# Attention rounds of a four-layer graph kernel: three DVE operands moved to PSUM, the key's variance bank shared, and a new order of the stages

## The chip, the core and the metric

The kernel runs on one core of a Trainium2 chip. A core has five engines that the text names as the profile does: PE (matrix products and transposes), DVE (VectorE), ACT (ScalarE), POOL (GpSimd, which here issues the indirect DMAs that gather and scatter rows), and SP (SyncE, which issues plain DMAs). Each runs its own instruction stream in order; they meet only at semaphores. The metric is the device time of one execution in microseconds (us). The kernel before takes 5269.19 us, the median of three runs (5268.41 to 5274.34). Engines compute on SBUF (128 partitions of ordinary buffer) and on PSUM (eight banks of 128 x 512 float32 values, which PE writes; DVE and ACT can read and write them; POOL cannot).

## The reference

Four graph layers run over a table of 50,000 nodes with 128 features. The change touches the first, three rounds of edge attention over 25,000 edges that are sorted by destination. What one round computes, cut to what matters:

```python
def _ln(x, w, b):
    m = jnp.mean(x, axis=-1, keepdims=True)
    v = jnp.var(x, axis=-1, keepdims=True)
    return (x - m) * jax.lax.rsqrt(v + EPS) * w + b

def _graph_attention(x, src, dst, nin_w, nin_b, Wqkv):
    s = _ln(x, nin_w, nin_b)
    qkv = s @ Wqkv
    q, k, v = jnp.split(qkv, 3, axis=-1)          # ... reshaped to heads
    scale = G_DIM ** (-0.5)
    att = q[src] * k[dst] * scale                 # element by element
    mx = jax.ops.segment_max(att, dst, num_segments=N)
    e = jnp.exp(att - mx[dst])
    z = jax.ops.segment_sum(e, dst, num_segments=N)
    a = e / z[dst]
    rst = jax.ops.segment_sum(v[src] * a, dst, num_segments=N)
    return rst.reshape(N, G_DIM)

for _ in range(DEPTH):                            # DEPTH = 3
    x = _ln(h, norm_w, norm_b)
    x = _graph_attention(x, src, dst, nin_w, nin_b, Wqkv)
    y = _ln(x, no_w, no_b)
    y = jax.nn.gelu(y @ W1 + b1, approximate=False) @ W2 + b2
    h = y + h
```

## The kernel before

`attention_rounds` walks over the edges in 50 chunks of 512, in each of three rounds. A chunk is four tiles of 128 edges. POOL gathers, with eight indirect DMAs (L594), the source rows into `hs` (three buffers) and the destination rows into `hd` (six buffers); four more (L604, `scatter`) write the new rows of the last edge of each destination into the table of the next round. Between the two stand some 20 stages on DVE, 19 on ACT and 18 on PE. The softmax over the edges of one destination is made by three scans along the columns, since these edges are neighbours: a running maximum (`max_before`, L682), the running sum of the exponentials (`sum_e`, z, L704), and that of the weighed values (`sum_ve`, u, L709). Where a destination's first edge stands, an old sum is multiplied by the exponential of a very negative number. `inverse_z` on ACT makes 1/z by a logarithm and an exponential; `softmax_out` on DVE multiplies u by it. The result r is centred and its variance taken by two PE products into the bank `ps_r` (`centred`, `variance`), `rstd_3` on ACT makes the scale, `norm_3` on DVE applies it, and a hidden layer of four products up, four gelus and four products down follows (L908, L820, L918). `new_rows` (L726) adds the old rows.

The order of the work is written out by hand. Each engine has a list of pairs (lag, stage) that `run_slots` walks once in a slot: in slot s, a stage with lag l works on chunk s - l. Semaphores tie the engines together, so a slot takes as long as the slowest engine or loop of waits. A stage waits for its inputs and for the reader of a buffer that it overwrites; the waits stand at the head of each stage. An entry (None, v.drain) empties DVE's pipeline so that the next stage may read what the last one wrote. Between two rounds the pipeline runs empty, since the gathers of a round read the table that the round before has scattered.

In round 2 DVE has one more stage, `add_x` (L653), between the stages; three tables follow later that the change doesn't touch.

## Time and profile before

| | before |
|---|---|
| median of three runs | 5269.19 us (5268.41 to 5274.34) |
| the profiled execution | 5261.08 us, its span 5259.3 us |
| PE, DVE, ACT, POOL busy over the span | 3965.0, 4534.7, 3678.7, 3948.7 us |
| granted clock of TensorE over the span | 0.868 of full speed |
| attention rounds | from about 620 to 3230 us of the span |

A slice of the profile's page is 131 us. In the slices of the rounds DVE, PE and ACT are mostly at nine tenths and POOL at seven; in the slices in which a round ends all are lower. The DMA engines are at one or two tenths there. An instruction's start is given in us from the start of the span, and its duration behind it; "issue" is time for which the profile shows no wait. DVE's and ACT's instructions overlap: one starts about 0.1 us before the end of the one before it, unless a drain or a wait stands between.

### The profile page before, as it was taken

Reading aid. Unit: us, or ns where it says so; the run is one execution under the profiler, and the core shown is the slowest. Engines: PE = TensorE matmul, PEld = TensorE weight load, DVE = VectorE, ACT = ScalarE, POOL = GpSimd, SP = SyncE. Lnnn points to the kernel's source line nnn. Section 1 sums busy time; section 2 is a strip of 40 time slices with the busy share of each in tenths; the row PEclk is TensorE's granted clock in tenths of the full one; section 3 lists DMA queues with packets and bytes.
Section 4 is the critical chain, followed back from the end, with each engine's and each line's share of the span. In section 5 each row is a group of like instructions: output and inputs, shape, how many; then the busy total and the mean of one; then the engine's idle time right before and its main releaser. Section 6 shows DMA issues by size and latency. Waiting matters only on the chain. (4 is left out here: it accounts for less than half of the span.)

```text
span 5259.3 us, 63832 instructions
## 1 busy us (share of the span) xinstructions
PE 3965.0 (75%) x13484; PEld 2086.9 (40%) x13484; DVE 4534.7 (86%) x14999; ACT 3678.7 (70%) x7316; POOL 3948.7 (75%) x3508
## 2 busy tenths in 40 slices
PE   1111289999969999987999996776767599978887
PEld 1111144444424444433444443444444355545554
DVE  6999899999969999978999996988888799977665
ACT  2333288999969999987999997766666588853222
POOL 5989767777757777756777775777777677767777
PEclk6555599999989999998999998877777799988888
DMA  7999711111111111111222222444444566642222
GB/s 238 345 341 346 240 33 41 45 45 46 43 31 38 43 44 45 46 33 45 56 59 62 62 63 75 157 155 164 157 167 144 168 204 207 211 154 62 65 67 55
DMA packets 257699, 605.08 MB, mean 115 GB/s; under 512 B 73950, under 2 KB 79550, under 8 KB 257316
## 3 DMA queue, kind: packets, MB, share of 16 engines
q1 hardware_dynamic: 148516, 402.73, 21.7%
q0 software_dynamic: 108800, 198.28, 14.6%
q8 instruction: 114, 1.87, 0.1%
q14 instruction: 269, 2.20, 0.1%
HBM read 288.90 MB, written 336.59 MB: 119 GB/s over the span
## 5 line engine op out<-in xcount | busy, mean ns | idle before, releaser
L594 POOL DMA_INDIRECT rounds_hd<-h_table,all_dst_idx x600 | 654.4, 1091 | 182.8 <-issue 181.9
L594 POOL DMA_INDIRECT rounds_hs<-h_table,all_src_idx x600 | 618.3, 1031 | 193.9 <-issue 181.9
L908 PE MATMUL rounds_ps_hid<-rounds_n,all_w 128*128 128x512 f32 x1200 | 615.2, 616 | 16.3 <-ACT rounds_hid L820 12.5
L604 POOL DMA_INDIRECT h_table<-rounds_new,all_end_idx x400 | 426.2, 1065 | 218.0 <-issue 119.4
L918 PE MATMUL rounds_ps_y<-rounds_hid,all_w 128*128 128x512 f32 x1200 | 568.7, 597 | 0.1
L519 PE MATMUL start_ps_cnt<-all_ones_row,start_count 1*128 1x1 f32 x400 | 93.0, 350 | 480.6 <-DVE start_count L477 480.6
L407 POOL DMA_INDIRECT start_gx<-in_x,all_dst_idx x200 | 360.3, 1801 | 98.4 <-issue 53.4
L820 ACT ACTIVATE rounds_hid<-rounds_ps_hid,all_b 128x512 f32<-128x512 f32 x600 | 395.4, 686 | 27.9 <-PE rounds_ps_hid L908 13.0
L918 PEld LDWEIGHTS rounds_ps_y<-rounds_hid,all_w 128*128 128x128 f32 x1200 | 219.5, 190 | 304.8 <-issue 284.9
L604 POOL DMA_INDIRECT x_table<-rounds_new,all_end_idx x200 | 213.5, 1068 | 108.8 <-issue 60.3
L1370 POOL DMA_INDIRECT x_table<-layer_new,all_end_idx x200 | 222.0, 1110 | 90.5 <-issue 63.1
L908 PEld LDWEIGHTS rounds_ps_hid<-rounds_n,all_w 128*128 128x128 f32 x1200 | 207.5, 193 | 204.4 <-ACT rounds_hid L820 88.2
L1007 POOL DMA_INDIRECT gat_gs<-x_table,all_src_idx x200 | 235.6, 1178 | 69.4 <-issue 58.8
L1007 POOL DMA_INDIRECT gat_gd<-x_table,all_dst_idx x200 | 239.0, 1195 | 61.0 <-issue 60.7
L519 PEld LDWEIGHTS start_ps_cnt<-all_ones_row,start_count 1*128 1x128 f32 x400 | 88.8, 322 | 485.0 <-DVE start_count L477 485.0
L1017 POOL DMA_INDIRECT x_table<-gat_new,all_end_idx x200 | 218.0, 1090 | 70.8 <-issue 60.2
L1672 POOL DMA_INDIRECT out<-layer_new,all_end_idx x200 | 222.1, 1110 | 61.8 <-issue 58.2
L100 DVE BATCH_NORM_STATS2 rounds_st<-rounds_hs 128x6 f32<-128x128 f32 x600 | 130.8, 280 | 151.3 <-DMA rounds_hd<-h_table,all_dst_idx 151.0
L1662 POOL DMA_INDIRECT layer_gs<-x_table,all_src_idx x200 | 201.0, 1005 | 70.8 <-issue 52.7
L1360 POOL DMA_INDIRECT layer_gs<-x_table,all_src_idx x200 | 192.2, 961 | 67.1 <-issue 53.0
L506 ACT ACTIVATE start_h<-start_x,start_sh,start_rs 128x128 f32<-128x128 f32 x392 | 156.0, 480 | 114.3 <-DVE start_sh L128 114.3
L869 PE MATMUL rounds_ps_v<-rounds_sq_s,all_mean_op 128*128 128x512 f32 x300 | 179.1, 681 | 49.2 <-DVE rounds_ve L699 47.5
(292 smaller groups left out, 12957.2 us busy)
## 6 DMA issues: line engine op xcount, KB each, us to landing
layer_xe<-edges SPq DMA_DIRECT2D x100, 256.0 KB, 4.8
start_x<-in_x SPq DMA_DIRECT2D x49, 512.0 KB, 5.4
h_table<-start_h SPq DMA_DIRECT2D x49, 512.0 KB, 6.4
h_table<-start_a SPq DMA_DIRECT2D x49, 512.0 KB, 5.1
h_table<-start_b SPq DMA_DIRECT2D x49, 512.0 KB, 6.1
x_table<-start_q SPq DMA_DIRECT2D x49, 512.0 KB, 3.5
x_table<-start_p SPq DMA_DIRECT2D x49, 512.0 KB, 4.5
gat_x<-x_table SPq DMA_DIRECT2D x49, 512.0 KB, 5.0
```

The lines of the kernel that those rows point to most:

```text
L407: pool.indirect_dma_start(out=tile(gx[m % 3], j), out_offset=None, in_=inp["x"][:, :], in_offset=AX(ap=tile(w["dst_idx"], c * TILES + j, 1 ...
L594: pool.indirect_dma_start(out=tile(rows, j), out_offset=None, in_=tabs[rnd][:, :], in_offset=AX(ap=tile(idx, c * TILES + j, 1), axis=0)).t ...
L604: pool.indirect_dma_start(out=tabs[rnd + 1][:, :], out_offset=AX(ap=tile(w["end_idx"], c * TILES + j, 1), axis=0), in_=tile(new[k], j), in ...
L820: a.activation(tile(hid[m % 2], j, CHUNK), ps_hid[j % 2][:, :], ACT.Gelu, bias=w["b1"][:, j:j + 1]).then_inc(t["gelu_done"], 1)
L908: pe.matmul(ps_hid[j % 2][:, :], tile(w["w1"], j), n3[m % 2][:, :], start=True, stop=True)\
L918: last = pe.matmul(t["ps_y"][:, :], tile(w["w2"], j), tile(hid[m % 2], j, CHUNK), start=j == 0, stop=j == HC - 1)
L1007: pool.indirect_dma_start(out=tile(rows, j), out_offset=None, in_=x1_tab[:, :], in_offset=AX(ap=tile(idx, c * TILES + j, 1), axis=0)).then ...
L1017: pool.indirect_dma_start(out=x2_tab[:, :], out_offset=AX(ap=tile(w["end_idx"], c * TILES + j, 1), axis=0), in_=tile(new[k], j), in_offset ...
L1360: pool.indirect_dma_start(out=tile(gs[m % 3], j), out_offset=None, in_=x2_tab[:, :], in_offset=AX(ap=tile(w["src_idx"], c * TILES + j, 1), ...
L1370: pool.indirect_dma_start(out=x3_tab[:, :], out_offset=AX(ap=tile(w["end_idx"], c * TILES + j, 1), axis=0), in_=tile(new[k], j), in_offset ...
L1662: pool.indirect_dma_start(out=tile(gs[m % 3], j), out_offset=None, in_=x3_tab[:, :], in_offset=AX(ap=tile(w["src_idx"], c * TILES + j, 1), ...
L1672: pool.indirect_dma_start(out=out[:, :], out_offset=AX(ap=tile(w["end_idx"], c * TILES + j, 1), axis=0), in_=tile(new[k], j), in_offset=No ...
```

## The change

Three values that DVE read from SBUF are now left in PSUM.

- `weigh_v` writes the weighed values back into `ps_v`, over the values that it read there, not into an SBUF buffer `ve`; `sum_ve` reads them from the bank.
- `inverse_z` still takes the logarithm into SBUF, but its exponential goes into `ps_v`, after the weighed values have been read; so it waits for `sum_ve` too. `softmax_out` reads the inverse from the bank. `ps_v` is then free for the next chunk's values only when `softmax_out` is through, and `project_v` waits for that.
- `rstd_3` leaves its exponential in `ps_r`, where `norm_3` reads it; `centred` of the next chunk waits for `norm_3`, not for the logarithm.

Since `ps_v` is held for longer, the variance of the source rows (`variance_s`), which also used `ps_v`, moves into `ps_k`, the key's bank, and `project_k` into that bank waits until ACT has made the scale from it (`rstd_s`). Two semaphores go and some are renamed.

The lists of stages are new on all four engines, with some lags one more or less; the number of slots of POOL before the loop falls from 6 to 5. The core of the diff:

```diff
@@ attention_rounds
-        first, turns = 6, 6
+        first, turns = 5, 6
@@ gpsimd
-                (6, scatter), (0, gather)], turns)
+                (0, gather), (5, scatter)], turns)
@@ vector
                 def weigh_v(c, m):
                     g = base + c
                     v.wait_ge(t["exp_done"], g + 1)
-                    v.wait_ge(t["v_bank"], 2 * g + 2)
-                    v.scalar_tensor_tensor(t["ve"][:, :], t["ps_v"][:, :], w["bqkv"][:, 2:3],
-                                           d[m % 2][:, CHUNK:2 * CHUNK], ALU.add, ALU.mult).then_inc(t["v_used"], 1)
+                    v.wait_ge(t["v_done"], g + 1)
+                    v.scalar_tensor_tensor(t["ps_v"][:, :], t["ps_v"][:, :], w["bqkv"][:, 2:3],
+                                           d[m % 2][:, CHUNK:2 * CHUNK], ALU.add, ALU.mult)
...
-                    v.tensor_tensor_scan(u[k][:, :], d[k][:, 0:CHUNK], t["ve"][:, :],
-                                         u[1 - k][:, CHUNK - 1:CHUNK], ALU.mult, ALU.add)
+                    v.tensor_tensor_scan(u[k][:, :], d[k][:, 0:CHUNK], t["ps_v"][:, :],
+                                         u[1 - k][:, CHUNK - 1:CHUNK], ALU.mult, ALU.add).then_inc(t["zu_ready"], 1)
...
-                    v.tensor_tensor(r[:, :], u[m % 2][:, :], rz[:, :], ALU.mult).then_inc(t["r_ready"], 1)
+                    v.tensor_tensor(r[:, :], t["ps_v"][:, :], u[m % 2][:, :], ALU.mult).then_inc(t["r_ready"], 1)
...
-                    v.tensor_tensor(n3[m % 2][:, :], r[:, :], rc[:, :], ALU.mult).then_inc(t["n3_ready"], 1)
+                    v.tensor_tensor(n3[m % 2][:, :], t["ps_r"][:, :], r[:, :], ALU.mult).then_inc(t["n3_ready"], 1)
...
                 stages = [
-                (1, spread_2), (None, v.drain), (1, moments_2), (2, arguments), (0, spread_1), (2, weigh_v),
...
+                (1, scale_s), (1, weigh), (3, softmax_out), (2, products), (None, v.drain), (2, max_before),
+                (1, add_bias), (None, v.drain), (5, new_rows), (1, spread_2), (2, above_max), (None, v.drain),
+                (2, arguments), (1, moments_2), (0, spread_1), (2, weigh_v), (None, v.drain), (2, sum_e),
+                (0, moments_1), (3, norm_3), (2, sum_ve), (None, v.drain), (1, normed_s)]
@@ scalar
                 def rstd_of_s(c, m):
-                    a.wait_ge(t["v_bank"], 2 * g + 1)
+                    a.wait_ge(t["k_bank"], 2 * g + 1)
...
-                    a.activation(t["rs"][:, :], t["ps_v"][:, :], ACT.Ln, bias=eps)
+                    a.activation(t["rs"][:, :], t["ps_k"][:, :], ACT.Ln, bias=eps)
...
                 def inverse_z(c, m):
                     g = base + c
-                    a.wait_ge(t["z_ready"], g + 1)
-                    if later(c, 1):
-                        a.wait_ge(t["r_ready"], g)
+                    a.wait_ge(t["zu_ready"], 2 * g + 1)
                     a.activation(rz[:, :], z[m % 2][:, :], ACT.Ln)
                     a.drain()
-                    a.activation(rz[:, :], rz[:, :], ACT.Exp, scale=-1.0).then_inc(t["rz_ready"], 1)
+                    a.wait_ge(t["zu_ready"], 2 * g + 2)
+                    a.activation(t["ps_v"][:, :], rz[:, :], ACT.Exp, scale=-1.0).then_inc(t["rz_ready"], 1)
...
-                    a.activation(rc[:, :], rc[:, :], ACT.Exp, scale=-0.5).then_inc(t["rstd3"], 1)
+                    a.activation(t["ps_r"][:, :], rc[:, :], ACT.Exp, scale=-0.5).then_inc(t["rstd3"], 1)
...
+                (1, rstd_2), (1, scale_2), (3, rstd_3), (1, rstd_of_s), (1, d_to_sbuf), (4, y_to_sbuf),
+                (0, rstd_1), (2, inverse_z), (1, scaled_k), (3, gelu_table), (3, gelu(0)), (3, gelu(1)),
+                (0, s_to_sbuf), (2, squares), (3, gelu(2)), (3, gelu(3)), (3, exp_table), (0, squares_s),
+                (1, exps)], turns)
@@ tensor
                 def variance_s(c, m):
...
-                        pe.wait_ge(t["v_used"], g)
-                    pe.matmul(t["ps_v"][:, :], w["mean_op"][:, :], t["sq_s"][:, :], start=True, stop=True)\
-                      .then_inc(t["v_bank"], 1)
+                        pe.wait_ge(t["k_ready"], g)
+                    pe.matmul(t["ps_k"][:, :], w["mean_op"][:, :], t["sq_s"][:, :], start=True, stop=True)\
+                      .then_inc(t["k_bank"], 1)
...
                 def project_k(c, m):
                     g = base + c
                     pe.wait_ge(t["cols_ready"], 2 * g + 2)
+                    pe.wait_ge(t["rstd_s"], g + 1)
...
                 def project_v(c, m):
                     if later(c, 1):
+                        pe.wait_ge(t["r_ready"], base + c)
...
                 def centred(c, m):
...
-                        pe.wait_ge(t["var_used"], g)
+                        pe.wait_ge(t["n3_ready"], g)
...
+                (4, y_to_rows), (0, s_to_cols), (2, centred), (3, up(2)), (3, up(3)), (0, weigh_s),
+                (2, variance), (1, project_v), (3, down(0)), (3, down(1)), (3, down(2)), (0, variance_s),
+                (0, d_to_cols), (3, down(3)), (2, up(0)), (0, project_k), (2, up(1)), (0, project_q)], turns)
```

On DVE, in a full slot of rounds 0 and 1, the built kernel before has this order between the maximum scan (L682) and the gathered rows' statistics (L100 on `hs`, `hd`); scans stand in these lists as SCALAR_TENSOR_TENSOR:

```order
L682 SCALAR_TENSOR_TENSOR rounds_mg<-rounds_att,rounds_mg,all_run_gap 128x512
L726 TENSOR_TENSOR rounds_new<-rounds_ps_y,rounds_hd 128x512
L635 SCALAR_TENSOR_TENSOR rounds_xd<-rounds_xd,rounds_ra,all_norm_b 128x128 x4
L687 TENSOR_TENSOR rounds_d<-rounds_att,rounds_mg 128x512
L100 BN_STATS rounds_st<-rounds_xd 128x6 x4
L105 BN_AGGR rounds_mb<-rounds_st 128x2 x4
L691 TENSOR_SCALAR rounds_d<-rounds_d 128x512
L692 TENSOR_SCALAR rounds_d<-rounds_d 128x512
L100 BN_STATS rounds_st<-rounds_hs 128x6 x4
L100 BN_STATS rounds_st<-rounds_hd 128x6 x4
L699 SCALAR_TENSOR_TENSOR rounds_ve<-rounds_ps_v,all_bqkv,rounds_d 128x512
```

The same place of DVE in the changed kernel:

```order
L682 SCALAR_TENSOR_TENSOR rounds_mg<-rounds_att,rounds_mg,all_run_gap 128x512
L635 SCALAR_TENSOR_TENSOR rounds_xd<-rounds_xd,rounds_ra,all_norm_b 128x128 x4
L726 TENSOR_TENSOR rounds_new<-rounds_ps_y,rounds_hd 128x512
L100 BN_STATS rounds_st<-rounds_xd 128x6 x4
L687 TENSOR_TENSOR rounds_d<-rounds_att,rounds_mg 128x512
L691 TENSOR_SCALAR rounds_d<-rounds_d 128x512
L692 TENSOR_SCALAR rounds_d<-rounds_d 128x512
L105 BN_AGGR rounds_mb<-rounds_st 128x2 x4
L100 BN_STATS rounds_st<-rounds_hs 128x6 x4
L100 BN_STATS rounds_st<-rounds_hd 128x6 x4
L699 SCALAR_TENSOR_TENSOR rounds_ps_v<-rounds_ps_v,all_bqkv,rounds_d 128x512
L704 SCALAR_TENSOR_TENSOR rounds_z<-rounds_d,rounds_z 128x512
```

Moved are the aggregation `moments_2` (L105), now behind the two tensor_scalars of `arguments`, and `new_rows` (L726), which now belongs to a chunk five slots back.

On ACT, from the large exponential `exps` (L790) to the scale of the gathered rows `rstd_1` (L120 and L122 on `ma`, `ra`), before:

```order
L790 ACTIVATE rounds_d<-rounds_d 128x1024
L755 ACTIVATE rounds_xd<-rounds_xd,rounds_rb 128x128 x4
L768 ACTIVATE rounds_sq_s<-rounds_ps_q,all_norm_bc 128x512
L826 ACTIVATE rounds_yT<-rounds_ps_y,all_b_col 128x512
L764 ACTIVATE rounds_dT<-rounds_ps_x 128x512
L776 ACTIVATE rounds_rs<-rounds_ps_v,all_eps_col 128x512
L778 ACTIVATE rounds_rs<-rounds_rs 128x512
L797 ACTIVATE rounds_rz<-rounds_z 128x512
L799 ACTIVATE rounds_rz<-rounds_rz 128x512
L120 ACTIVATE rounds_lv<-rounds_ma,all_eps_col 128x8
L122 ACTIVATE rounds_ra<-rounds_lv 128x8
```

And in the changed kernel, whose line numbers behind L790 are a few less:

```order
L790 ACTIVATE rounds_d<-rounds_d 128x1024
L120 ACTIVATE rounds_lv<-rounds_mb,all_eps_col 128x4
L122 ACTIVATE rounds_rb<-rounds_lv 128x4
L755 ACTIVATE rounds_xd<-rounds_xd,rounds_rb 128x128 x4
L806 ACTIVATE rounds_rc<-rounds_ps_r,all_eps_col 128x512
L808 ACTIVATE rounds_ps_r<-rounds_rc 128x512
L776 ACTIVATE rounds_rs<-rounds_ps_k,all_eps_col 128x512
L778 ACTIVATE rounds_rs<-rounds_rs 128x512
L764 ACTIVATE rounds_dT<-rounds_ps_x 128x512
L825 ACTIVATE rounds_yT<-rounds_ps_y,all_b_col 128x512
L120 ACTIVATE rounds_lv<-rounds_ma,all_eps_col 128x8
L122 ACTIVATE rounds_ra<-rounds_lv 128x8
```

Into this stretch came `rstd_2` (the first L120, L122) and `rstd_3` (L806, L808); out of it went `squares_s` (L768) and `inverse_z` (L797, L799).

## Rows read from the trace of the kernel before

**Rows 1.** Windows, one slot: us from:to, length, busy (x instructions) of each engine, PEclk, DMA share, GB/s

```profile
1129.79:1145.96 16.17, 15.33 (x44) 6.85 (x43) 15.14 (x48) 15.30 (x29) 12.51 (x13) 1.00 0.17 45
```

**Rows 2.** Groups of POOL, 720 to 1430 us: busy, mean ns | idle before

```profile
L594 POOL DMA_INDIRECT rounds_hd<-h_table,all_dst_idx x172 | 190.0, 1105 | 52.4 <-issue 52.4
L604 POOL DMA_INDIRECT h_table<-rounds_new,all_end_idx x174 | 187.3, 1076 | 53.0 <-issue 53.0
L594 POOL DMA_INDIRECT rounds_hs<-h_table,all_src_idx x172 | 176.7, 1027 | 52.4 <-issue 52.4
```

**Rows 3.** Timeline of DVE, new_rows of chunks 0 and 45: start, us, what

```profile
699.29 0.67 DVE L726 TENSOR_TENSOR rounds_new<-rounds_ps_y,rounds_hd 128x512 f32<-128x512 f32 x1
...
1442.13 0.67 DVE L726 TENSOR_TENSOR rounds_new<-rounds_ps_y,rounds_hd 128x512 f32<-128x512 f32 x1
...
2444.15 0.67 DVE L726 TENSOR_TENSOR rounds_new<-rounds_ps_y,rounds_xe 128x512 f32<-128x512 f32 x1
...
3179.67 0.67 DVE L726 TENSOR_TENSOR rounds_new<-rounds_ps_y,rounds_xe 128x512 f32<-128x512 f32 x1
```

**Rows 4.** Timeline of DVE, one slot of round 0 [idle before <- releaser]

```profile
1144.76 1.28 DVE L682 TENSOR_TENSOR_SCAN rounds_mg<-rounds_att,rounds_mg,all_run_gap 128x512 f32<-128x512 f32 x1
...
1149.30 0.38 DVE L105 BATCH_NORM_AGGREGATE rounds_mb<-rounds_st 128x2 f32<-128x6 f32 x4
...
1149.91 0.42 DVE L692 TENSOR_SCALAR rounds_d<-rounds_d 128x512 f32<-128x512 f32 x1
...
1150.92 0.87 DVE L100 BATCH_NORM_STATS2 rounds_st<-rounds_hs 128x6 f32<-128x128 f32 x4 [0.60 <-DMA rounds_hd<-h_table,all_dst_idx]
...
1157.71 0.73 DVE L714 TENSOR_TENSOR rounds_r<-rounds_u,rounds_rz 128x512 f32<-128x512 f32 x1
...
1160.08 0.74 DVE L677 SCALAR_TENSOR_TENSOR rounds_att<-rounds_ps_q,all_bqkv,rounds_ks 128x512 f32<-128x512 f32 x1
...
1160.91 1.28 DVE L682 TENSOR_TENSOR_SCAN rounds_mg<-rounds_att,rounds_mg,all_run_gap 128x512 f32<-128x512 f32 x1
```

**Rows 5.** Timeline of POOL, five DMAs, then of DVE, the u scan

```profile
1145.32 1.47 POOL L594 DMA_INDIRECT rounds_hd<-h_table,all_dst_idx  x1 [0.30 <-issue]
...
1149.60 1.29 POOL L604 DMA_INDIRECT h_table<-rounds_new,all_end_idx  x1 [0.30 <-issue]
...
1160.21 0.94 POOL L594 DMA_INDIRECT rounds_hd<-h_table,all_dst_idx  x1 [0.30 <-issue]
...
1186.08 0.98 POOL L604 DMA_INDIRECT h_table<-rounds_new,all_end_idx  x1 [0.30 <-issue]
...
1187.37 1.95 POOL L594 DMA_INDIRECT rounds_hs<-h_table,all_src_idx  x1 [0.30 <-issue]
...
1187.27 1.26 DVE L709 TENSOR_TENSOR_SCAN rounds_u<-rounds_d,rounds_u,rounds_ve 128x512 f32<-128x512 f32 x1
```

**Rows 6.** The scan L477 by its source line: ns min/median/max

```profile
L477 DVE TENSOR_TENSOR_SCAN start_count<-start_same,start_count,start_ones x50: 1277/2280/3964, 52.4 to 612.1; 128x512 f32<-128x512 f32 x50
```

**Rows 7.** Timeline of ACT, one slot of round 0

```profile
1148.27 0.69 ACT L807 ACTIVATE rounds_rc<-rounds_ps_r,all_eps_col 128x512 f32<-128x512 f32 x1
...
1149.71 0.30 ACT L120 ACTIVATE rounds_lv<-rounds_mb,all_eps_col 128x4 f32<-128x4 f32 x1
...
1150.36 1.06 ACT L790 ACTIVATE rounds_d<-rounds_d 128x1024 f32<-128x1024 f32 x1
...
1152.49 0.67 ACT L768 ACTIVATE rounds_sq_s<-rounds_ps_q,all_norm_bc 128x512 f32<-128x512 f32 x1
...
1154.50 0.69 ACT L776 ACTIVATE rounds_rs<-rounds_ps_v,all_eps_col 128x512 f32<-128x512 f32 x1 [0.28 <-PE rounds_ps_v L869]
...
1155.79 0.62 ACT L797 ACTIVATE rounds_rz<-rounds_z 128x512 f32<-128x512 f32 x1
...
1157.36 0.21 ACT L122 ACTIVATE rounds_ra<-rounds_lv 128x8 f32<-128x8 f32 x1
```

**Rows 8.** Group of add_x, by form, round 2

```profile
L653 DVE TENSOR_TENSOR rounds_xe<-rounds_xe,rounds_hd 128x512 f32<-128x512 f32 x47 | 32.2, 685 | 0.0
```

More of the change, by code:

```diff
@@ L728, in _ @@
                 stages = [
-                (1, spread_2), (None, v.drain), (1, moments_2), (2, arguments), (0, spread_1), (2, weigh_v),
-                (None, v.drain), (3, norm_3), (2, sum_e), (2, sum_ve), (0, moments_1), (None, v.drain),
-                (1, normed_s), (2, softmax_out), (0, scale_s), (0, weigh), (1, products), (None, v.drain),
-                (1, max_before), (4, new_rows), (0, add_bias), (None, v.drain), (1, above_max)]
+                (1, scale_s), (1, weigh), (3, softmax_out), (2, products), (None, v.drain), (2, max_before),
+                (1, add_bias), (None, v.drain), (5, new_rows), (1, spread_2), (2, above_max), (None, v.drain),
+                (2, arguments), (1, moments_2), (0, spread_1), (2, weigh_v), (None, v.drain), (2, sum_e),
+                (0, moments_1), (3, norm_3), (2, sum_ve), (None, v.drain), (1, normed_s)]
                 if rnd == ROUNDS - 1:
@@ L806, in rstd_3 @@
                     a.wait_ge(t["r_bank"], 2 * (base + c) + 2)
-                    a.activation(rc[:, :], t["ps_r"][:, :], ACT.Ln, bias=eps).then_inc(t["var_used"], 1)
+                    a.activation(rc[:, :], t["ps_r"][:, :], ACT.Ln, bias=eps)
                     a.drain()
-                    a.activation(rc[:, :], rc[:, :], ACT.Exp, scale=-0.5).then_inc(t["rstd3"], 1)
+                    a.activation(t["ps_r"][:, :], rc[:, :], ACT.Exp, scale=-0.5).then_inc(t["rstd3"], 1)
                 def gelu_table(c, m):
@@ L829, in _ @@
                 run_slots(a, EDGE_CHUNKS, EDGE_CHUNKS, [
-                (1, d_to_sbuf), (1, rstd_of_s), (2, inverse_z), (0, rstd_1), (3, gelu_table), (1, scaled_k),
-                (3, gelu(0)), (3, gelu(1)), (2, squares), (3, gelu(2)), (0, s_to_sbuf), (3, gelu(3)),
-                (3, exp_table), (2, rstd_3), (0, rstd_2), (1, exps), (0, scale_2), (0, squares_s), (3, y_to_sbuf)], turns)
+                (1, rstd_2), (1, scale_2), (3, rstd_3), (1, rstd_of_s), (1, d_to_sbuf), (4, y_to_sbuf),
+                (0, rstd_1), (2, inverse_z), (1, scaled_k), (3, gelu_table), (3, gelu(0)), (3, gelu(1)),
+                (0, s_to_sbuf), (2, squares), (3, gelu(2)), (3, gelu(3)), (3, exp_table), (0, squares_s),
+                (1, exps)], turns)
         @block.tensor
```

22 lines of the change are left out of this document (9 added, 13 removed).

## The prediction

> **What bounds the kernel now.** I read the page's slices first: the change lies wholly in the three attention rounds, about 620 to 3230 us of the span, where all engines are near full. The windows view of one slot (the work between two new_rows, one chunk of 512 edges advanced) shows how near: in 16.17 us DVE is busy 15.14, ACT 15.30, PE 15.33 at granted clock 1.00, and POOL 12.51 [rows 1]. POOL looks idlest and is the one that never waits: between its DMA instructions stands only 0.3 us of "issue". The grouped rows of POOL over round 0 give its slot: 4 x (1.105 + 1.027 + 1.076) = 12.83 us for eight gathers and four scatters, plus 12 x 0.305 = 3.66 of issue, 16.5 us [rows 2]. The new_rows marks say the same: chunks 0 to 45 of round 0 take (1442.13 - 699.29) / 45 = 16.51 us each; round 1 read alike gives 16.56; round 2, where add_x is added, 16.34 [rows 3]. So POOL bounds rounds 0 and 1, and DVE waits for the last gather, 0.6 us in the slot shown [rows 4].
>
> Why is POOL's slot 16.5? An undisturbed DMA is 0.94 to 0.98 [rows 5], so twelve with issue need about 4 x (0.94 + 0.96 + 0.99) + 3.66 = 15.2. The other 1.3 us come from DVE. The DMA that starts at 1145.32 takes 1.47: it starts inside the max scan (1144.76 to 1146.04) and ends 0.75 after it. The one at 1187.37 starts inside the u scan (1187.27 to 1188.53) and takes 1.95. The one at 1149.60 starts with the first of the two tensor_scalars (the second ends at 1150.33) and takes 1.29. But the one at 1160.21 starts inside products, 1160.08 to 1160.82, whose one big input is in PSUM, and takes 0.94 [rows 4, 5]. I read: a DMA that starts while DVE runs an op with two SBUF tensors (or a tensor_scalar) is held until that op ends, then needs another 0.75 to 0.87 us.
>
> The Trainium skill ("SBUF — State Buffer", Who interferes with whom) has this as a rule: DVE with two SBUF inputs, or in a 2-port mode, shares a port with a GpSimd instruction that reads SBUF, and whoever is first keeps it for the whole instruction. By this rule the u scan, softmax_out and norm_3 no longer hold POOL once one input is in PSUM; the trace agrees for products.
>
> **The change part by part.** No work is removed; the counts per slot on DVE, ACT and PE are the same, and POOL's sequence in a round is the same too (scatter 6 before gather, and gather before scatter 5, give one order).
>
> 1. PSUM operands. u scan, softmax_out and norm_3 lose their second SBUF input. Nearest rows for their own time: tensor_tensor with PSUM and SBUF 0.67 (new_rows), with two SBUF 0.69 and 0.73 [rows 3, 4]. I take -0.05 us a slot, between -0.15 and 0; for the scan 1.26 as now, with an upper end of 2.28 from the median of the one scan in the trace that is slower [rows 6]. weigh_v writes PSUM; I take its 0.73. ACT's two exponentials write PSUM: no row; 0.63 taken, between 0.61 and 0.69 by its other rows of that size [rows 7]. The page "VectorE: DVE Perf Modes" of the Trainium skill (The TRN2 errata) speaks against the change: a PSUM source costs 120 cycles of fixed time against 58, which by its 0.96 GHz would be, as an estimate, 0.065 us more on each of three ops, 0.2 us a slot of DVE; new_rows at 0.67 against 0.69 does not agree, and DVE has room for it.
>
> 2. New waits. The exponential of inverse_z now waits for the u scan too; in the order it comes 3 us later in ACT's slot, and softmax_out starts another 1 us later, so it is hidden in a full slot and costs about 0.5 us once, at each round's end. variance_s waits for scaled_k of the chunk before (done 7 us earlier in ACT's order) instead of weigh_v: the wait of ACT for variance_s, 0.28 in the slot shown, goes [rows 7]. centred waits for norm_3 of the chunk before, half a slot earlier. project_k waits for rstd_s, which ACT makes before d_to_sbuf, that project_k needs anyway.
>
> 3. New order. I looked for the loops that close in one slot.
> - ACT alone: the slot of 16.15 less its waits, 0.28 before rstd_of_s, 0.1 to 0.2 more before the gelus, and the 0.1 of overlap that each breaks: 15.6.
> - DVE alone: 16.15 less the gather wait 0.6: 15.5.
> - DVE and ACT together: scale_s to the end of arguments, then exps, rstd_2, scale_2, rstd_3, rstd_of_s, d_to_sbuf, y_to_sbuf, rstd_1, then scale_s of the next chunk. Before, the same DVE stages stand from softmax_out (1157.71, a slot earlier 1141.56) to the second tensor_scalar's end at 1150.33: 8.8 us, less moments_2 (0.30), which now stands behind: 8.5. ACT: from exps at 1150.36 to the end of rstd_1 at 1157.57 are 7.21; less squares_s 0.57 (0.67 and 0.1 of overlap), the wait 0.28 with the overlap of 0.1 that it broke, and inverse_z 1.22 (two of 0.61); plus rstd_3 1.44 (1148.27 to 1149.71) and rstd_2 0.65: 7.1. With 0.1 for signals: 15.7 us [rows 4, 7].
> - PE with its waits: 15.33 busy [rows 1]; up0 waits for norm_3, up2 for gelu 0; laid out by these rows it keeps about 0.5 us of room.
> So without POOL a slot takes 15.7 us. In round 2 add_x (0.69, start to start 0.6) [rows 8] stands between scale_s and arguments, inside the third loop: 16.3.
>
> 4. POOL at that pace. Zero at scale_s; DVE then holds POOL at 0.1 to 0.5 (scale_s), 3.2 to 4.3 (max scan), 7.0 to 7.4 (above_max), 7.7 to 8.2 (tensor_scalars), 11.2 to 12.2 (z scan). new_rows ends at 6.3, the scatter may start then. In a slot of 15.7: scatters at 6.7, 8.0, 9.3, 10.6; gathers at 11.9 (held 0.3 by the z scan), 13.5, 14.8, 16.0 (held 0.2 by the next scale_s), 17.4, 18.6, 19.9, 21.1; next scatter 22.4, which is 15.7 on. This closes, since the z scan lets the first gather go at a fixed time; the hold is about 0.5 us a slot, not 1.3. In the slot shown spread_1 could start 1.6 us after the last gather's instruction (that ended 0.3 before the scatter at 1149.60, spread_1 came at 1150.92) [rows 4, 5]; here that instruction ends at 22.1 and spread_1 stands at 24.4, so the gather is in time. I add 0.05 for disturbed slots: 15.75.
>
> 5. Ends of a round. Lags grow by one for new_rows, shrink by one for scatter; from spread_1 of chunk 49 to its new_rows before are 53 us, and the stages on that way are the same. I count zero, with 3 us either way per round.
>
> **Sum**, against the profiled execution, 5261.1 us (span 5259.3), which is 8 us under the median 5269.2: round 0, 45 x (16.51 - 15.75) = 34; round 1, 45 x (16.56 - 15.75) = 36; round 2, 45 x (16.34 - 16.30) = 2, and 3 to 6 for slots 46 to 49 and the fill, which run at the same pace. Together 75: 5186 profiled, 5194 as median.
>
> **The rivals.**
> - POOL stays the bound. If the gather gates spread_1, the scatter starts at 7.4 or later, its first DMA meets the tensor_scalars (0.3) and its fourth, at 11.9, the middle of the z scan (0.7): 15.2 + 1.0 = 16.2 a slot, and that closes as well: DVE waits for the gather again. Saved: 45 x (0.31 + 0.36) + 5 = 35, time 5234. For it: the trace of before sits in such a state. Against it: in the fill POOL has gathered ahead and its first scatter waits for new_rows, which starts it in the other.
> - The holds don't depend on the operands' place but on DVE being busy; then POOL keeps about 1.3 us and 16.5: 5265. Against it: the DMA inside products.
> - Slower: a scan that reads PSUM is slow. At 2.28 us [rows 6] DVE's slot is 15.5 + 1.0 = 16.5 in rounds 0 and 1, no gain, and 17.1 in round 2, 45 x 0.8 = 36 lost: 5305. It decides from 1.0 us more on (in round 2 from 0.3). For it: no row shows a scan from PSUM; against: the spread of that row (its shortest is 1.277) looks like holding by POOL in a stage where POOL computes, not like the scan itself.
> - All loops are freer than I sum (ACT 15.5, add_x's loop 16.1): 45 x 0.5 + 45 x 0.2 more: 5163.
>
> **Numbers.** Forecast 0.50, POOL bound 0.22, nothing gained 0.08, slower 0.10, faster still 0.10. The forecast's own range is 5175 to 5212. The range that leaves two in ten out goes from 5160 to 5252. A change of 0.2% (10 us) is what a measurement of this kernel can tell from none. Faster 0.82, same 0.07, slower 0.11.
>
> **What would show it.** new_rows marks 15.7 to 15.8 apart in rounds 0 and 1, 16.2 to 16.3 in round 2; POOL DMA means near 1.0 instead of 1.03 to 1.10; "POOL h_table <- DVE new_rows" waits inside the rounds, or none and DVE no longer waiting for the gather; the u scan at 1.26 to 1.30; ACT without the wait at rstd_of_s. Wrong: a fourth scatter DMA of 1.6 us in every slot (POOL bound), a u scan near 2 us, PE waits that weren't there, or a round's end longer by over 3 us.

## The result, and the profile after

The changed kernel takes 5235.71 us, the median of four runs (5225.08 to 5240.71), beside 5270.57 us for the kernel before (its three runs of the table above and a fourth). The ratio is 0.993, 95% interval 0.9912 to 0.9949. So it is faster, by 35 us where I had forecast 75. The profiled execution took 5240.39 us (span 5238.6), 21 us less than that of before; it is one of the two longest of the four runs. The sums by trace below are made against these 21.

Windows view of the kernel after, one slot of round 0 in the columns of [rows 1], then the groups of POOL of [rows 2]:

```profile
1212.79:1228.80 16.01, 14.72 (x43) 6.67 (x42) 15.04 (x47) 15.03 (x28) 12.35 (x13) 1.00 0.15 47
...
L604 POOL DMA_INDIRECT h_table<-rounds_new,all_end_idx x178 | 209.6, 1177 | 65.8 <-issue 54.5 <-DVE rounds_new L726 11.4
L594 POOL DMA_INDIRECT rounds_hs<-h_table,all_src_idx x172 | 165.6, 963 | 52.4 <-issue 52.4
L594 POOL DMA_INDIRECT rounds_hd<-h_table,all_dst_idx x172 | 163.6, 951 | 52.4 <-issue 52.4
```

The gathers fell from 1.105 and 1.027 to 0.951 and 0.963 us, nearly undisturbed; the scatters rose from 1.076 to 1.177. POOL still waits for almost nothing. (A "hold" is the time by which a DMA instruction of POOL is lengthened by an op of DVE.) The marks of new_rows (those of [rows 3]):

```profile
699.24 0.69 DVE L726 TENSOR_TENSOR rounds_new<-rounds_ps_y,rounds_hd 128x512 f32<-128x512 f32 x1
...
1421.95 0.69 DVE L726 TENSOR_TENSOR rounds_new<-rounds_ps_y,rounds_hd 128x512 f32<-128x512 f32 x1
...
2403.66 0.69 DVE L726 TENSOR_TENSOR rounds_new<-rounds_ps_y,rounds_xe 128x512 f32<-128x512 f32 x1
...
3159.67 0.69 DVE L726 TENSOR_TENSOR rounds_new<-rounds_ps_y,rounds_xe 128x512 f32<-128x512 f32 x1
```

(1421.95 - 699.24) / 45 = 16.06 us a slot in round 0, 16.14 in round 1 by the same reading, and 16.80 in round 2. Against 16.51, 16.56 and 16.34 that is 20 and 19 us won and 21 lost; the round ends and the rest give 2 more. One slot of DVE in round 0 (as [rows 4]; in brackets the wait before the instruction), and then POOL's scatter of the same slot:

```profile
1212.14 0.69 DVE L726 TENSOR_TENSOR rounds_new<-rounds_ps_y,rounds_hd 128x512 f32<-128x512 f32 x1
...
1215.87 0.87 DVE L100 BATCH_NORM_STATS2 rounds_st<-rounds_hs 128x6 f32<-128x128 f32 x4 [0.49 <-DMA rounds_hd<-h_table,all_dst_idx]
...
1218.25 1.28 DVE L704 TENSOR_TENSOR_SCAN rounds_z<-rounds_d,rounds_z 128x512 f32<-128x512 f32 x1
...
1214.63 1.02 POOL L604 DMA_INDIRECT h_table<-rounds_new,all_end_idx  x1 [0.30 <-issue]
...
1218.56 1.77 POOL L604 DMA_INDIRECT h_table<-rounds_new,all_end_idx  x1 [0.30 <-issue]
```

This is the loop that sets rounds 0 and 1. The fourth scatter DMA (1218.56) starts 0.3 into the z scan (1218.25 to 1219.53), is held to its end and takes 1.77 instead of 0.98; POOL is that much later with its gathers, DVE waits 0.49 for the last one, and so both arrive at the same places a slot later. DVE waits so for the gather in 43 and 41 of the 45 slots of rounds 0 and 1. Only the first slot of a round is another. In round 0, DVE and then POOL:

```profile
700.63 0.67 DVE L687 TENSOR_TENSOR rounds_d<-rounds_att,rounds_mg 128x512 f32<-128x512 f32 x1
...
704.69 1.28 DVE L704 TENSOR_TENSOR_SCAN rounds_z<-rounds_d,rounds_z 128x512 f32<-128x512 f32 x1
...
718.38 0.88 DVE L100 BATCH_NORM_STATS2 rounds_st<-rounds_hs 128x6 f32<-128x128 f32 x4 [0.50 <-DMA rounds_hd<-h_table,all_dst_idx]
...
700.75 1.50 POOL L604 DMA_INDIRECT h_table<-rounds_new,all_end_idx  x1 [15.47 <-DVE rounds_new L726]
...
705.16 1.61 POOL L604 DMA_INDIRECT h_table<-rounds_new,all_end_idx  x1 [0.30 <-issue]
```

Here the scatter waited for new_rows (which ended at 699.93) and started 0.82 behind it, inside above_max; its first DMA was held, its fourth fell into the z scan. That slot took 15.45, but POOL's next scatter starts 1.8 behind new_rows and no longer waits for it, DVE waits 0.50 for the gather in the next slot, and from there on the loop above holds.

Round 2 of the kernel after, DVE and then POOL:

```profile
2733.46 0.68 DVE L653 TENSOR_TENSOR rounds_xe<-rounds_xe,rounds_hd 128x512 f32<-128x512 f32 x1
...
2736.67 0.69 DVE L726 TENSOR_TENSOR rounds_new<-rounds_ps_y,rounds_xe 128x512 f32<-128x512 f32 x1
...
2738.06 0.67 DVE L687 TENSOR_TENSOR rounds_d<-rounds_att,rounds_mg 128x512 f32<-128x512 f32 x1
...
2742.12 1.28 DVE L704 TENSOR_TENSOR_SCAN rounds_z<-rounds_d,rounds_z 128x512 f32<-128x512 f32 x1
...
2733.58 1.38 POOL L594 DMA_INDIRECT rounds_hd<-h_table,all_dst_idx  x1 [0.30 <-issue]
...
2738.17 1.52 POOL L604 DMA_INDIRECT x_table<-rounds_new,all_end_idx  x1 [0.67 <-issue]
...
2742.59 1.60 POOL L604 DMA_INDIRECT x_table<-rounds_new,all_end_idx  x1 [0.30 <-issue]
```

Three holds within 11 us of POOL: a gather by add_x (1.38 for 0.94), the first scatter by above_max (1.52 for 0.98), the fourth by the z scan (1.60). And the scatter waits for new_rows: that ends at 2737.36, the scatter starts at 2738.17, 0.81 later, and the view of waits calls the gap "issue". The slot from 2736.67 on takes 16.10, and DVE waits for no gather in it; but its holds come to 1.9 us, so in the next one DVE waits 0.78 for the last gather, and that slot takes 16.9. Slots of 16.10 and of about 17.0 alternate so through most of the round.

### The profile page after: what moved, and what is told of

It is laid out like the page before. It is cut to its first block and busy times, and to the rows that moved or that the text cites. A ratio compares the mean times of both kernels' runs of the same rounds, so it can differ in the third digit from the quotient of the medians.

```text
span 5238.6 us, 63703 instructions
## 1 busy us (share of the span) xinstructions
PE 3911.4 (75%) x13484; PEld 2072.4 (40%) x13484; DVE 4525.3 (86%) x14999; ACT 3670.1 (70%) x7316; POOL 3903.7 (75%) x3508
## 5 line engine op out<-in xcount | busy, mean ns | idle before, releaser
L594 POOL DMA_INDIRECT rounds_hs<-h_table,all_src_idx x600 | 584.4, 974 | 193.8 <-issue 181.9
L594 POOL DMA_INDIRECT rounds_hd<-h_table,all_dst_idx x600 | 591.6, 986 | 182.8 <-issue 181.3
L604 POOL DMA_INDIRECT h_table<-rounds_new,all_end_idx x400 | 467.1, 1168 | 219.3 <-issue 120.3
L604 POOL DMA_INDIRECT x_table<-rounds_new,all_end_idx x200 | 227.4, 1137 | 127.0 <-issue 65.3
L100 DVE BATCH_NORM_STATS2 rounds_st<-rounds_hs 128x6 f32<-128x128 f32 x600 | 129.8, 279 | 128.2 <-DMA rounds_hd<-h_table,all_dst_idx 128.1
L790 ACT ACTIVATE rounds_d<-rounds_d 128x1024 f32<-128x1024 f32 x150 | 158.5, 1057 | 102.4 <-DVE rounds_d L692 102.3
```

Source lines behind the costliest of these rows:

```text
L594: pool.indirect_dma_start(out=tile(rows, j), out_offset=None, in_=tabs[rnd][:, :], in_offset=AX(ap=tile(idx, c * TILES + j, 1), axis=0)).t ...
L604: pool.indirect_dma_start(out=tabs[rnd + 1][:, :], out_offset=AX(ap=tile(w["end_idx"], c * TILES + j, 1), axis=0), in_=tile(new[k], j), in ...
```

## The experiments

All are versions of the changed kernel. The columns: the time and its ratio to the kernel before, which was run beside each version again (medians 5264 to 5272); the us of a slot in rounds 0, 1, 2, by the marks of chunks 0 and 45; and "held", the us in a slot by which POOL's DMAs exceed 0.94 (gathers) and 0.98 (scatters), which are the undisturbed durations in these traces. Twelve such DMAs with their issue make 15.1 us; where POOL waits for nothing, a slot is 15.1 and the holds (before 15.1 + 1.4, after 15.1 + 0.93). The slots and holds are from one trace of each version.

| kernel | median us | ratio, 95% interval | us a slot | held |
|---|---|---|---|---|
| before | 5270.57 | 1 | 16.51, 16.56, 16.34 | 1.40, 1.45, 1.24 |
| after | 5235.71 | 0.993 (0.9912 to 0.9949) | 16.06, 16.14, 16.80 | 0.93, 0.92, 1.32 |
| add_x moved | 5231.82 | 0.9924 (0.9904 to 0.9945) | 16.14, 16.15, 16.43 | 0.96, 0.93, 1.13 |
| moments_1 first | 5212.65 | 0.9891 (0.9869 to 0.9912) | 16.08, 16.11, 16.24 | 0.93, 0.91, 0.72 |
| both of these | 5229.79 | 0.9922 (0.9908 to 0.9935) | 16.14, 16.02, 16.58 | 0.97, 0.88, 1.36 |
| SBUF operands | 5483.72 | 1.0399 (1.0375 to 1.0424) | 18.41, 18.53, 17.41 | 3.28, 3.32, 2.20 |
| z scan from PSUM | 5207.89 | 0.9879 (0.9856 to 0.9902) | 15.99, 16.00, 16.20 | 0.85, 0.86, 0.72 |
| old order | 5218.26 | 0.9894 (0.9879 to 0.991) | 16.04, 16.05, 16.04 | 0.94, 0.94, 0.93 |
| new_rows early | 5206.19 | 0.9882 (0.9866 to 0.9897) | 15.83, 15.97, 16.39 | 0.63, 0.84, 0.95 |
| new_rows early, add_x | 5187.72 | 0.9846 (0.9831 to 0.986) | 16.08, 15.86, 16.21 | 0.92, 0.73, 0.83 |
| early, z from PSUM | 5194.26 | 0.9863 (0.9842 to 0.9883) | 15.84, 15.82, 16.39 | 0.57, 0.68, 0.95 |
| early, both moves | 5202.47 | 0.988 (0.9863 to 0.9897) | 16.05, 16.05, 16.12 | 0.92, 0.91, 1.01 |

**add_x moved.** It stands at index 4 of the stage list, in both kernels. Before, that was just ahead of spread_1, in the wait for the gather; in the new list it is between products and the max scan.

```diff
-                    stages.insert(4, (4, add_x))
+                    stages.insert(14, (4, add_x))
```

> The changed kernel, with add_x put back just ahead of spread_1 (entry 14 of DVE's list instead of 4). Theory P (the place of add_x lost round 2: between products and the max scan it holds a gather of POOL by 0.4 us in each slot and makes DVE's way to new_rows 0.7 longer, while ahead of spread_1 it would lie in DVE's wait for the gather): rounds 0 and 1 unchanged at 16.05 to 16.15 us a slot, round 2 from 16.80 to 16.1-16.3, total 5205 to 5215 against 5236. Theory Q (round 2 is slower because all loops got tighter, wherever add_x stands): round 2 stays at 16.6 or more, total 5230 to 5240.

Round 2 fell from 16.80 to 16.43, which is 17 us of a trace. The place is a part of the loss there, but neither theory was met: round 2 stayed above 16.3, and the total, 5232 and not 5205 to 5215, lies in the other theory's range; it is only 4 us under the kernel after, whose own runs lie 16 us apart.

**moments_1 ahead of sum_e.** The z scan then stands some 0.5 us later in the slot.

```diff
-                (2, arguments), (1, moments_2), (0, spread_1), (2, weigh_v), (None, v.drain), (2, sum_e),
-                (0, moments_1), (3, norm_3), (2, sum_ve), (None, v.drain), (1, normed_s)]
+                (2, arguments), (1, moments_2), (0, spread_1), (2, weigh_v), (None, v.drain), (0, moments_1),
+                (2, sum_e), (3, norm_3), (2, sum_ve), (None, v.drain), (1, normed_s)]
```

> The changed kernel, with sum_e (z scan) and moments_1 exchanged on DVE, so that the z scan starts 0.53 us later. Theory H (POOL bounds rounds 0 and 1 because the fourth scatter DMA starts 0.2 to 0.5 us inside the z scan and is held 0.7 us by it): the fourth scatter now starts 0.1 to 0.3 us ahead of the scan and passes, the next DMA is held by 0.1 or less, slots fall to 15.5 to 15.7 in rounds 0 and 1; total 5190 to 5205. Theory L (the slot is bounded by the way new_rows, scatter, gather, landing, spread_1, or by a loop of DVE and ACT near 16.0): no change, 5230 to 5240; a slot of 16.0 without any hold in it would show it.

The hold at the z scan went for the most part (the DMAs that start in it in rounds 0 and 1 are 0.15 over on average, before the move 0.65), and rounds 0 and 1 stayed at 16.1, so neither theory was right. Timeline of this kernel, POOL and DVE:

```profile
1048.69 1.59 POOL L594 DMA_INDIRECT rounds_hd<-h_table,all_dst_idx  x1 [0.30 <-issue]
...
1048.24 1.28 DVE L682 TENSOR_TENSOR_SCAN rounds_mg<-rounds_att,rounds_mg,all_run_gap 128x512 f32<-128x512 f32 x1
```

A gather is held by the max scan instead, by 0.65. The 23 us that it gains on the kernel after came in round 2 (16.80 to 16.24, 25 us of a trace).

**Operands back in SBUF,** with the new order kept.

```diff
-                    v.scalar_tensor_tensor(t["ps_v"][:, :], t["ps_v"][:, :], w["bqkv"][:, 2:3],
+                    v.scalar_tensor_tensor(t["ve"][:, :], t["ps_v"][:, :], w["bqkv"][:, 2:3],
...
-                    v.tensor_tensor(r[:, :], t["ps_v"][:, :], u[m % 2][:, :], ALU.mult).then_inc(t["r_ready"], 1)
+                    v.tensor_tensor(r[:, :], u[m % 2][:, :], rz[:, :], ALU.mult).then_inc(t["r_ready"], 1)
...
-                    v.tensor_tensor(n3[m % 2][:, :], t["ps_r"][:, :], r[:, :], ALU.mult).then_inc(t["n3_ready"], 1)
+                    v.tensor_tensor(n3[m % 2][:, :], r[:, :], rc[:, :], ALU.mult).then_inc(t["n3_ready"], 1)
```

> The changed kernel's order, lags and waits, with the three operands back in SBUF (ve, rz, rc). Theory H (a DMA that starts inside a DVE op with two SBUF tensors is held until it ends): the first gather, that starts 0.07 us into the u scan, and the DMAs that start inside softmax_out and norm_3, are held again, up to 1.0 us a slot; POOL's slot becomes 16.5 to 17.0, total 5270 to 5320. Theory O (the order alone made the gain, the operands' place nothing): 5230 to 5240.

It is 4% slower than before: in direction the first theory, but far outside its 5270 to 5320, since the holds came to 3.3 us a slot and not to 1.9. Timeline of this kernel, POOL and then DVE:

```profile
1036.78 1.99 POOL L594 DMA_INDIRECT rounds_hs<-h_table,all_src_idx  x1 [0.31 <-issue]
...
1036.70 1.27 DVE L709 TENSOR_TENSOR_SCAN rounds_u<-rounds_d,rounds_u,rounds_ve 128x512 f32<-128x512 f32 x1
...
1040.39 0.68 DVE L714 TENSOR_TENSOR rounds_r<-rounds_u,rounds_rz 128x512 f32<-128x512 f32 x1
```

The u scan holds a DMA (1.99 us, undisturbed 0.94 to 0.98); one at 1040.57, inside softmax_out, takes 1.33. Over all three rounds 139 DMAs that start in the u scan are on average 1.00 us over here, and 137 in softmax_out 0.39. In the kernel after, with a PSUM input, 138 in the u scan are 0.04 over and 135 in softmax_out less than 0.01, while 148 that start in its z scan, with two SBUF inputs still, are 0.56 over. So it is the operands' place that decides, and the duration of the ops is nearly the same from either (u scan 1.28 and 1.27, softmax_out 0.68 and 0.68). This kernel also has ACT wait for softmax_out before it overwrites `rz`; what that wait alone costs was not run, but POOL waits for nothing, and 15.1 + 3.3 is the slot.

**The z scan too reads PSUM.** This kernel doesn't compute the softmax denominator.

```diff
-                    v.tensor_tensor_scan(z[k][:, :], d[k][:, 0:CHUNK], d[k][:, CHUNK:2 * CHUNK],
+                    v.tensor_tensor_scan(z[k][:, :], d[k][:, 0:CHUNK], t["ps_v"][:, :],
...
-                    a.activation(rz[:, :], z[m % 2][:, :], ACT.Ln)
+                    a.activation(rz[:, :], d[m % 2][:, CHUNK:2 * CHUNK], ACT.Ln)
```

> The changed kernel in which the z scan reads the weighed values in ps_v instead of the exponentials (one SBUF tensor and one in PSUM), and the logarithm reads the exponentials in place of z, so the softmax denominator is not computed. Same order, same counts. Theory H: no hold at the fourth scatter, slots of 15.5 to 15.6 in rounds 0 and 1 (DVE's own), round 2 below 16.5; total 5185 to 5200. Theory L (another loop of 16.0): no change, 5230 to 5240.

Only 0.07 to 0.14 a slot came of it in rounds 0 and 1, so the theory of the hold, with 15.5 to 15.6, missed: with the z scan harmless, a gather is held about 0.6 by the max scan. Taking one hold away lets the phase between POOL and DVE slide to the next. Nearly all of the 28 us under the kernel after is round 2 (16.80 to 16.20), with add_x where it was.

**Both moves:** the two lines of moments_1 first, and with them

```diff
-                    stages.insert(4, (4, add_x))
+                    stages.insert(14, (4, add_x))
```

> The changed kernel with both edits of before: sum_e behind moments_1, and add_x ahead of spread_1. Theory W (each slot's phase follows the gather that DVE waits for, so whatever hold goes, the next op that a DMA starts in takes its place): rounds 0 and 1 as with the exchange alone, 16.1; round 2 16.1 to 16.4; total 5205 to 5215, not below 5200. Theory A (the two gains add): 5213 less 4 or more in each of the 45 slots' tenths, 5190 to 5205.

The two gains don't add: round 2 is 16.58, worse than with moments_1 first alone (16.24). One gather DMA is held by the max scan and another by the z scan in the same slot. The total, 5230, is outside the ranges of both theories. Why this round runs in that state is not settled.

**The old order,** with the PSUM operands, the shared bank and the new waits (the four lists with their lags and `first` as in the kernel before):

```diff
-        first, turns = 5, 6
+        first, turns = 6, 6
...
-                (0, gather), (5, scatter)], turns)
+                (6, scatter), (0, gather)], turns)
...
-                (1, scale_s), (1, weigh), (3, softmax_out), (2, products), (None, v.drain), (2, max_before),
+                (1, spread_2), (None, v.drain), (1, moments_2), (2, arguments), (0, spread_1), (2, weigh_v),
...
```

> The PSUM operands, the shared bank and the new waits alone, with the lists, lags and slot counts of the kernel before on all engines. Theory H: the holds by the u scan, norm_3 and softmax_out go, those by the max scan (0.54) and the tensor_scalars (0.31) stay; slots of 16.1 in all three rounds instead of 16.51, 16.56, 16.34; total 5215 to 5230, the same as the changed kernel, so that the new order by itself brought nothing. Theory N (the new order is what made the gain, and the new waits need it): 5255 or more.

As the first theory had it, the operands, with the bank and the waits, bring it to 5218 without the new order. That is below the kernel after, and the intervals of the two ratios just don't overlap. The slot of round 0 fell by 0.47 against the kernel before, and the holds by 0.46, so the holds account for it. Marks of this kernel:

```profile
702.90 0.67 DVE L726 TENSOR_TENSOR rounds_new<-rounds_ps_y,rounds_hd 128x512 f32<-128x512 f32 x1
...
1424.76 0.67 DVE L726 TENSOR_TENSOR rounds_new<-rounds_ps_y,rounds_hd 128x512 f32<-128x512 f32 x1
```

16.04 a slot, and 16.04 in round 2 as well. The new order brings nothing in rounds 0 and 1 (16.06 and 16.14) and costs 0.76 a slot in round 2, 34 us; against that it reaches the first mark 3.7 us sooner and needs 3 to 4 us less from mark 45 to the next round's first (127.4 and not 131.4).

**new_rows early:** ahead of add_bias, 1.3 us sooner in the slot (1.2 instead of 2.5 behind the max scan's start).

```diff
-                (1, add_bias), (None, v.drain), (5, new_rows), (1, spread_2), (2, above_max), (None, v.drain),
+                (5, new_rows), (1, add_bias), (None, v.drain), (1, spread_2), (2, above_max), (None, v.drain),
```

> The changed kernel with new_rows one stage earlier on DVE, ahead of add_bias, which is 1.2 us. Theory S (what the prediction missed is the 0.8 us from new_rows' end to the scatter's start: the scatter starts so late in DVE's slot that its first DMA meets above_max and its fourth the z scan, and POOL then sets the pace; 1.2 us earlier it would find the free phase that was predicted): rounds 0 and 1 fall to 15.5 to 15.7, DVE no longer waits for the gather; total 5190 to 5205. Theory W (the gather's wait locks the phase anyway, wherever new_rows stands): rounds 0 and 1 stay at 15.9 to 16.1, total 5225 to 5240.

5206 is just above the first theory's range, and its slots, 15.83 and 15.97, aren't the 15.5 to 15.7 that it gave. The trace shows why: three paces (times of a slot) in rounds with one and the same code. Timeline of the z scan of DVE, two marks of each pace, and a scatter of the third:

```profile
720.16 1.34 DVE L704 TENSOR_TENSOR_SCAN rounds_z<-rounds_d,rounds_z 128x512 f32<-128x512 f32 x1
...
735.94 1.34 DVE L704 TENSOR_TENSOR_SCAN rounds_z<-rounds_d,rounds_z 128x512 f32<-128x512 f32 x1
...
1113.92 1.28 DVE L704 TENSOR_TENSOR_SCAN rounds_z<-rounds_d,rounds_z 128x512 f32<-128x512 f32 x1
...
1129.45 1.28 DVE L704 TENSOR_TENSOR_SCAN rounds_z<-rounds_d,rounds_z 128x512 f32<-128x512 f32 x1
...
1270.47 1.28 DVE L704 TENSOR_TENSOR_SCAN rounds_z<-rounds_d,rounds_z 128x512 f32<-128x512 f32 x1
...
1286.70 1.28 DVE L704 TENSOR_TENSOR_SCAN rounds_z<-rounds_d,rounds_z 128x512 f32<-128x512 f32 x1
...
1287.07 1.70 POOL L604 DMA_INDIRECT h_table<-rounds_new,all_end_idx  x1 [0.30 <-issue]
```

First 15.78: the scatter waits for new_rows. Then 15.53: nobody waits, DVE and POOL are both full, and POOL is held only 0.4 a slot. From 1238 on 16.1 to 16.2: the phase of the kernel after, fourth scatter inside the z scan, DVE waiting for the gather. The first two lasted 35 slots of round 0 and 20 of round 1, counted to the first slot in which DVE waits for the gather; the third, into which the round has lapsed, lasted from there until its last slots. In round 2 DVE waits for no gather at all, and nearly every slot takes 16.37.

The two changes of pace are in the trace too, POOL and then DVE:

```profile
996.54 0.94 POOL L594 DMA_INDIRECT rounds_hd<-h_table,all_dst_idx  x1 [0.30 <-issue]
...
1009.85 1.07 POOL L594 DMA_INDIRECT rounds_hd<-h_table,all_dst_idx  x1 [0.30 <-issue]
...
1012.47 1.87 POOL L594 DMA_INDIRECT rounds_hd<-h_table,all_dst_idx  x1 [0.30 <-issue]
...
1234.03 1.63 POOL L604 DMA_INDIRECT h_table<-rounds_new,all_end_idx  x1 [0.30 <-issue]
...
996.57 1.28 DVE L682 TENSOR_TENSOR_SCAN rounds_mg<-rounds_att,rounds_mg,all_run_gap 128x512 f32<-128x512 f32 x1
...
1012.30 1.28 DVE L682 TENSOR_TENSOR_SCAN rounds_mg<-rounds_att,rounds_mg,all_run_gap 128x512 f32<-128x512 f32 x1
...
1234.03 0.68 DVE L687 TENSOR_TENSOR rounds_d<-rounds_att,rounds_mg 128x512 f32<-128x512 f32 x1
```

At 15.78 a slot a gather starts some 0.03 ahead of the max scan (996.54 and 996.57) and passes. In one slot a gather before it takes 1.07, held 0.13 by weigh; the next but one then starts 0.17 inside the max scan (1012.47), is held 0.93, and the pace is 15.53. There the first scatter starts with above_max, less than 0.01 ahead of it in most slots, and passes, until at 1234.03 it is held 0.65; its fourth falls into the z scan, and the round has lapsed. The same two holds, of 0.92 to 0.93 by the max scan and of 0.65 by above_max, stand ahead of the lapse in both rounds of this version and of the two that follow.

**new_rows early, and add_x moved:** the diff just above, and

```diff
-                    stages.insert(4, (4, add_x))
+                    stages.insert(14, (4, add_x))
```

> new_rows ahead of add_bias and add_x ahead of spread_1. Theory S: rounds 0 and 1 at 15.5 to 15.7 and round 2 at 16.0 to 16.2, total 5170 to 5190. Theory W: rounds 0 and 1 at 15.9 to 16.1, round 2 16.1 to 16.4, total 5205 to 5230.

5187.72 us, ratio 0.9846: the lowest median, 44 us under the kernel after by the ratios; the interval overlaps with that of the next version. The total is in the first theory's range, but the slots of the trace aren't; that trace is of a run of 5196, the longest but one of five. Rounds 0 and 1 have the same code as the version above, yet took 16.08 and 15.86 where that took 15.83 and 15.97, since the lapse came after 12 and 28 slots. Round 2 fell from 16.39 to 16.21.

**new_rows early, the z scan from PSUM** (again without the softmax denominator): the diffs of these two versions together, of which the scan's line is

```diff
-                    v.tensor_tensor_scan(z[k][:, :], d[k][:, 0:CHUNK], d[k][:, CHUNK:2 * CHUNK],
+                    v.tensor_tensor_scan(z[k][:, :], d[k][:, 0:CHUNK], t["ps_v"][:, :],
```

> The changed kernel with new_rows ahead of add_bias, and the z scan reading its second input from PSUM (the weighed values) and inverse_z's logarithm reading exps, so that the softmax denominator isn't computed. With new_rows early, rounds 0 and 1 run 15.5 to 15.8 us a slot for 11 to 35 slots and then lapse to 16.1 to 16.2, in which the fourth scatter is held 0.6 by the z scan and DVE waits for the gather. Theory T: the z scan's hold is what keeps the lapsed state going; without it both rounds stay at 15.5 to 15.8, so 30 us come off beside new_rows early alone (5206): 5165 to 5185. Rival M: after a lapse the max scan's hold takes its place, as it did when only the z scan was changed (15.9 a slot): 5195 to 5210.

The rival was right on what happens, though 5194 is 1 us under its range: the lapse comes all the same (after 39 and 25 slots), to 15.9 to 16.0. Timeline of this kernel after a lapse:

```profile
1975.04 1.58 POOL L594 DMA_INDIRECT rounds_hd<-h_table,all_dst_idx  x1 [0.30 <-issue]
...
1974.58 1.28 DVE L682 TENSOR_TENSOR_SCAN rounds_mg<-rounds_att,rounds_mg,all_run_gap 128x512 f32<-128x512 f32 x1
```

The max scan holds 0.64 in place of the z scan.

**new_rows early, and both moves,** so that the list reads

```diff
-                (1, add_bias), (None, v.drain), (5, new_rows), (1, spread_2), (2, above_max), (None, v.drain),
-                (2, arguments), (1, moments_2), (0, spread_1), (2, weigh_v), (None, v.drain), (2, sum_e),
-                (0, moments_1), (3, norm_3), (2, sum_ve), (None, v.drain), (1, normed_s)]
+                (5, new_rows), (1, add_bias), (None, v.drain), (1, spread_2), (2, above_max), (None, v.drain),
+                (2, arguments), (1, moments_2), (0, spread_1), (2, weigh_v), (None, v.drain), (0, moments_1),
+                (2, sum_e), (3, norm_3), (2, sum_ve), (None, v.drain), (1, normed_s)]
```

> The changed kernel with all three moves: new_rows ahead of add_bias, moments_1 ahead of sum_e, add_x ahead of spread_1. Swap alone moved the hold from the z scan to the max scan and left 16.1 a slot; early new_rows with add_x moved gives 5188. Theory T (the lapsed state needs the hold at the z scan, and the swap moves the z scan earlier in the slot): the lapse comes later or not at all, 5165 to 5180. Rival M (a lapse ends in another hold just as long, and gains of moves do not add): 5185 to 5205.

5202, the rival again: the best round 2 of the versions with the new order (16.12, most slots 15.9 to 16.1), but rounds 0 and 1 lapse after two slots.

## Why the prediction was right and wrong

Right was the bound (POOL never waits, and its DMAs are lengthened by DVE ops with two SBUF inputs), and so the direction and the range. Point by point:

1. PSUM operands: right. One reading under it was not: of the scatter DMA at 1149.60 [rows 5] I named the end of the second tensor_scalar, 1150.33, behind which it ends by only 0.56. It fits the first one (L691, 1149.60 to 1150.00 in that trace), with 0.89 behind its end. The u scan takes 1.27 (forecast 1.26 to 1.30), weigh_v into PSUM 0.74, softmax_out 0.68, norm_3 0.66, ACT's exponential into `ps_v` 0.60. The rivals "holds don't depend on the operands' place" and "a scan from PSUM is slow" fell by the kernel with SBUF operands. The Trainium skill ("SBUF — State Buffer", Who interferes with whom) describes this exclusion by the number of SBUF inputs; the averages of the u scan above, 1.00 and 0.04, agree. The fixed cost of a PSUM source ("VectorE: DVE Perf Modes", The TRN2 errata) doesn't show: in the changed order softmax_out takes 0.68 and norm_3 0.66 both from PSUM and from SBUF (0.73 [rows 4] and 0.69 in the order of before).

2. New waits: right. The wait at rstd_of_s is gone (27.8 us in 43 times in round 0 of before, 1.1 in 3 in the whole trace after), and centred, project_k and project_v wait for nothing new. By the new order PE now waits 1.1 a slot for norm_3 and ACT 0.5 for arguments; since POOL sets these slots, they cost nothing here.

3. The loops without POOL, 15.7 a slot: right in size; with new_rows early they ran at 15.53 and 15.78. In round 2 I forecast 16.30 and got 16.80. The loop itself was about right: with add_x in that same place, and no wait for a gather, most slots of round 2 took 16.09 with moments_1 first and 16.37 with new_rows early. What failed is that add_x was counted as 0.6 of DVE time alone, and POOL's walk was not made for this round. add_x also has two SBUF inputs and holds a gather (45 cases in round 2, mean 0.41), which with the holds at above_max and the z scan makes 1.9 us in every other slot, more than POOL can make up. This term was mis-sized by 0.5 a slot, 22 us. Not add_x alone: moved it gives 16.43, and left in place with the z scan moved or from PSUM 16.24 and 16.20; there the DMAs that start in add_x are 0.01 and 0.05 over. That it had moved at all doesn't show in the diff: the index is unchanged, the list is not.

4. POOL's walk at that pace: here is the step that failed. I had the scatter start at 6.7, 0.4 behind the end of new_rows at 6.3. It starts 0.8 behind it (0.82 in the first slot of round 0, 0.81 in the row of round 2; where the pipeline runs empty at the end of the first round, the trace of before already had 0.77). So it starts at 7.1, inside above_max, and its first DMA takes 1.5. The walk is then 7.1, 8.9, 10.2, 11.5, and the z scan begins at 11.2: the fourth is inside, where I had it 0.6 ahead. The first slot of round 0 shows just this walk (700.75, 1.50, and 705.16, 0.47 into the scan). The state that I called the likeliest isn't reached, and what is left is my first rival, for which I had worked out 16.2 a slot and 5234 us; it is 16.06 to 16.14 and 5235.7. That the total agrees so well is luck in part: the rival had 30 us from rounds 0 and 1 and nothing lost in round 2, the trace has 39 and -21, and its run saved 21 us, not 35. I had set against it that the fill starts the pipeline in the other state; the fill does (the scatter waits for new_rows), and one slot later it is gone. The runs with new_rows early show both halves of that: the quick pace of 15.5 to 15.8 exists, and it can't be counted on, since rounds 0 and 1 of those versions (early alone, with add_x, with z from PSUM) fell out of it after 12 to 39 slots, and with both moves after two. So the right delay would have changed the forecast, but a walk that closes was not enough either: it doesn't say how narrowly each DMA passes the ops beside it.

5. Round ends: right. Mark 45 to the next round's first mark went from 129.2 and 127.7 to 127.4 and 127.9.

The sum: of the 34 and 36 forecast for rounds 0 and 1, 20 and 19 came; of 2 for round 2 came -21, of 3 for the rest 2. Step 4 cost 31, step 3 cost 23. What pushes a round off the quick pace stands in the traces: starts that miss an op by 0.03 and by less than 0.01, and that a delay of 0.13 or less moves into it. At 15.53 POOL is full (its twelve DMAs from 1113.83 on sum to 11.9 with their holds, and 3.6 of issue make 15.5), so a delay isn't made up. Why a gather is held by weigh in one slot and passes in the others is open; in the slot of the hold it starts 0.09 behind the start of weigh, in the one before it 0.08.
